# Two attention layers in one kernel: reordering the second phase's prologue

**Profiler page.** The page is one execution under the profiler, slowest core; times in us unless marked ns, Lnnn a source line. Parts: engine busy times, 40 slices in busy tenths (PEclk is TensorE's granted clock), DMA queues, the critical chain, the costliest instruction groups (busy, mean ns, idle before and its releaser), DMA issues. The chain is left out here.

```text
span 2810.7 us, 43888 instructions
## 1 busy us (share of the span) xinstructions
PE 2677.0 (95%) x13890; PEld 1947.2 (69%) x13890; DVE 1829.2 (65%) x3276; ACT 1223.1 (44%) x2040; POOL 1344.7 (48%) x598
## 2 busy tenths in 40 slices
PE   5899999999999999999999689999999999999997
PEld 3566666666656666666664478888888888888886
DVE  4666666666666665666664666676777767766673
ACT  2355555555555555555555323333333333333332
POOL 0266656666656666665666234334333333343332
PEclk9999999999999999999998799999999999999999
DMA  7556656665666566656653411111111111111100
GB/s 182 125 97 96 95 80 95 100 99 78 99 99 100 78 99 98 97 80 96 96 80 58 147 35 50 49 49 49 49 46 48 47 40 41 42 49 47 36 30 31
DMA packets 114915, 211.44 MB, mean 75 GB/s; under 512 B 12408, under 2 KB 14508, under 8 KB 114876
## 3 DMA queue, kind: packets, MB, share of 16 engines
q1 hardware_dynamic: 78012, 143.81, 22.1%
q10 hardware_dynamic: 36864, 67.13, 18.0%
HBM read 74.87 MB, written 34.18 MB: 39 GB/s over the span
## 5 line engine op out<-in xcount | busy, mean ns | idle before, releaser
L877 DVE TENSOR_REDUCE negmax<-max_bank 128x1 f32<-128x512 f32 x1024 | 681.5, 687 | 320.0 <-PE max_bank L504 318.4
L743 ACT ACTIVATE probs<-exp_bank 128x512 f32<-128x512 f32 x1024 | 586.9, 597 | 520.0 <-PE exp_bank L519 463.9
L282 POOL TENSOR_TENSOR probs_sum<-probs_sum,probs 128x2048 f32<-128x2048 f32 x126 | 581.0, 4611 | 73.6 <-ACT probs L743 69.3
L282 POOL TENSOR_TENSOR probs_sum<-probs 128x2048 f32<-128x2048 f32 x63 | 288.4, 4578 | 572.8 <-ACT probs L743 572.8
L519 PE MATMUL exp_bank<-q_stack,k_stack 100*128 100x512 f32 x1024 | 433.7, 433 | 23.7 <-ACT probs L743 23.1
L504 PE MATMUL max_bank<-k_stack,q_stack 98*128 98x512 f32 x1024 | 423.5, 418 | 23.7 <-DVE negmax L877 18.8
L519 PEld LDWEIGHTS exp_bank<-q_stack,k_stack 100*128 100x128 f32 x1024 | 194.2, 190 | 168.1 <-ACT probs L743 89.3
L504 PEld LDWEIGHTS max_bank<-k_stack,q_stack 98*128 98x128 f32 x1024 | 193.2, 190 | 144.5 <-issue 58.8
L1498 POOL TENSOR_TENSOR sT_lo<-silu,sT_hi 128x512 fp32r<-128x512 f32 x128 | 173.2, 1374 | 174.6 <-DVE sT_hi L1613 174.6
L530 PE MATMUL y_bank<-probs,v_sb 128*32 128x512 f32 x2048 | 249.9, 606 | 0.0
L1279 PE MATMUL b_work<-ident,area 128*128 128x128 f32 x1536 | 192.8, 280 | 27.7 <-DVE area L1582 14.1
(11 more groups left out here) (203 smaller groups left out, 5284.1 us busy)
## 6 DMA issues: line engine op xcount, KB each, us to landing
q_stack<-q_stage ACTq DMA_DIRECT2D x128, 256.0 KB
k_stack<-k_stage ACTq DMA_DIRECT2D x128, 256.0 KB
x_sb<-in_x SPq DMA_DIRECT2D x16, 1024.0 KB, 5.6
q_stack<-q_stage SPq DMA_DIRECT2D x64, 256.0 KB
k_stack<-k_stage SPq DMA_DIRECT2D x64, 256.0 KB
yT_scratch<-y_stage SPq DMA_DIRECT2D x64, 256.0 KB
area<-yT_scratch SPq DMA_DIRECT2D x16, 1024.0 KB, 5.0
area<-in_x SPq DMA_DIRECT2D x64, 256.0 KB, 2.8
```

Of the source, the lines that this page charges most:

```text
L282: eng.tensor_tensor(probs_sum[:, :, :], so_far, probs[:, mt, :, :], ALU.add).then_inc(probs_added, 1)
L743: act.activation(probs[:, mt, j, :], exp_bank[k % 2][:, :], ACT.Exp).then_inc(exp_done, 1)
L877: dve.tensor_reduce(negmax[:, m:m + 1], max_bank[m % 2][:, :], AXX, ALU.max, negate=True).then_inc(max_done, 1)
```

**Timings so far.**

| what | value |
|---|---|
| time, median of 3 runs | 2807.4 us (2806.84 to 2807.41) |
| profiled execution, its own time | 2812.55 us |
| its span | 2810.7 us, mean granted clock 0.983 |
| TensorE busy | 2677.0 us, 95% of the span |
| VectorE busy | 1829.2 us, 65% |
| ScalarE, GpSimd busy | 1223.1 us, 1344.7 us |

**Reference program.**

```python
# layer 0, per batch row (16 rows, T = 512, D = 512, H = 16): phase one makes y
y = softmax((ln(x) @ q_w + q_b) . (ln(x) @ k_w + k_b)) @ (ln(x) @ v_w + v_b)
h = silu(layer_norm(y, sb_norm_w, sb_norm_b) * (1 + scale) + shift) @ out_w + out_b
x = x + h
# layer 1, per batch row (H = 8): all in phase two, as is the second half of layer 0
xn = _ln(x, ln_w, ln_b)
q = xn @ Wq + bq
k = xn @ Wk + bk + (1.0 - src_mask) * -1000000.0
q = softmax(q, axis=feature of a head);  k = softmax(k, axis=position)
v = (xn @ Wv + bv) * src_mask
att = einsum('bnhd,bnhl->bhdl', k, v);   y = einsum('bnhd,bhdl->bnhl', q, att)
hh = silu(_ln(y, ln2_w, ln2_b) * (1.0 + scale) + shift) @ W_out + b_out
x = x + hh
```

**Modification.** Loads: the weight of v and the row of out0 go ahead of x; q's weight and the other rows follow. Each row and each split has a semaphore of its own. VectorE normalises y0 before it splits out0; it splits v after X, and q and out1 inside the first iteration, between the last maximum of k and the first addition of v; the bias row of v is added right after C's statistics. TensorE makes the value bias product between S and C, takes the first tile of C part by part as the low parts of silu come, starts the first K tile part by part as the parts of x1 come, and waits for each split where it is first used.

```diff
-        rows_in = sem("rows_in")
+        row_in = {n: sem(f"row_{n}_in") for n in rows}
...
-        w_hi_done, w_split = {n: sem(f"b_w{n}_hi_done") for n in WEIGHTS}, sem("b_w_split")
+        w_hi_done, w_split = ({n: sem(f"b_w{n}_{what}") for n in WEIGHTS} for what in ("hi_done", "split"))
...
             load_weight("k", k_w)
+            load_weight("v", v_w)
...
+            load_row("out0", out0_b)
             for tt in range(TT):
                 load_x(0, tt)
-            for n, v in (("out0", out0_b), ("q", q_b), ("v", v_b), ("out1", out1_b)):
-                sp.dma_start(rows[n][:, :], v.partition_broadcast(P)).then_inc(rows_in, DMA)
+            load_weight("q", q_w)
+            load_row("v", v_b)
             load_mask_bias(0)
-            load_weight("v", v_w)
-            load_weight("q", q_w)
+            load_row("q", q_b)
+            load_row("out1", out1_b)
             load_weight("out1", out1_w)
...
-            def three_passes(out, lhs, rhs):
+            def three_passes(out, lhs, rhs, wait_part=None):
                 for kt in range(KT):
+                    if wait_part:
+                        wait_part(kt)
...
             def C(kind, b, count):
-                pe.wait_ge(sT_lo_done, count)
+                if kind != "start":
+                    pe.wait_ge(sT_lo_done, count)
+
+                def silu_part(kt):
+                    pe.wait_ge(sT_lo_done, kt + 1)
+
                 for tt in range(TT):
-                    by_position(kind, b, "C", tt, sT, weights("out0"))
+                    by_position(kind, b, "C", tt, sT, weights("out0"), silu_part if kind == "start" and tt == 0 else None)
...
             def K(kind, b):
-                wait_x1T(pe, kind, b)
+                if kind != "first":
+                    wait_x1T(pe, kind, b)
+
+                def x1T_part(kt):
+                    wait_read(pe, "start", 0, "X", kt)
+
                 for g in range(NG):
-                    by_feature(kind, b, "K", g, weights("k"), x1T)
+                    by_feature(kind, b, "K", g, weights("k"), x1T, x1T_part if kind == "first" and g == 0 else None)
...
             S("start", 0, 0)
-            pe.wait_ge(w_split, 1)
-            C("start", 0, KT)
             pe.wait_ge(lnb_rep_done, 1)
             bias_product("v", att_bank)
+            pe.wait_ge(w_split["out0"], 1)
+            C("start", 0, KT)
             pe.wait_ge(bias_done, 1)
             bias_product("q", sums_bank)
             X("start", 0, 0)
-            pe.wait_ge(bias_done, 3)
-            pe.wait_ge(w_split, len(WEIGHTS))
+            pe.wait_ge(w_split["k"], 1)
 
             def iteration(kind, b):
                 K(kind, b)
                 if kind != "first":
                     L(kind, b, b - 1)
+                else:
+                    pe.wait_ge(w_split["v"], 1)
                 V(kind, b, (0, 1))
+                if kind == "first":
+                    pe.wait_ge(bias_done, 3)
+                    pe.wait_ge(w_split["q"], 1)
...
             iteration("first", 0)
+            pe.wait_ge(w_split["out1"], 1)
...
+            def bias_row(n, i):
+                dve.wait_ge(row_in[n], DMA)
+                dve.wait_ge(bias_made, 2 + i)
+                dve.tensor_tensor(rows[n][:, :], (att_bank, sums_bank)[i][:, :], rows[n][:, :], ALU.add).then_inc(bias_done, 1)
...
             A("start", 0, 0)
+            normalise("y0", 0, yn, yn)
             low_of_w("out0")
-            normalise("y0", 0, yn, yn)
...
             highs_of_silu("start", 0, "S")
             low_of_w("k")
-            low_of_w("v")
             C("start", 0, 0)
-            low_of_w("q")
+            bias_row("v", 0)
             normalise("x1", 0, x_sb, x1hat)
             for kt in range(KT):
                 X("start", 0, 0, kt)
-            low_of_w("out1")
-            dve.wait_ge(rows_in, 4 * DMA)
-            for i, n in enumerate("vq"):
-                dve.wait_ge(bias_made, 2 + i)
-                dve.tensor_tensor(rows[n][:, :], (att_bank, sums_bank)[i][:, :], rows[n][:, :], ALU.add).then_inc(bias_done, 1)
-            dve.wait_ge(bias_done, 3)
+            low_of_w("v")
+            bias_row("q", 1)
 
             def iteration(kind, b):
...
                 k_max(kind, b, NG - 1)
-                if kind != "first":
+                if kind == "first":
+                    low_of_w("q")
+                    low_of_w("out1")
+                    dve.wait_ge(bias_done, 3)
+                else:
                     highs_of_silu(kind, b, "L")
```

More of the change, by code:

```diff
@@ L1197, in _, with load_row @@
             load_weight("k", k_w)
+            load_weight("v", v_w)
+            def load_row(n, v):
+                sp.dma_start(rows[n][:, :], v.partition_broadcast(P)).then_inc(row_in[n], DMA)
+            load_row("out0", out0_b)
             for tt in range(TT):
                 load_x(0, tt)
-            for n, v in (("out0", out0_b), ("q", q_b), ("v", v_b), ("out1", out1_b)):
-                sp.dma_start(rows[n][:, :], v.partition_broadcast(P)).then_inc(rows_in, DMA)
+            load_weight("q", q_w)
+            load_row("v", v_b)
             load_mask_bias(0)
-            load_weight("v", v_w)
-            load_weight("q", q_w)
+            load_row("q", q_b)
+            load_row("out1", out1_b)
             load_weight("out1", out1_w)
@@ L1260, in _, with by_position, by_feature @@
             x1T, sT = (x1T_hi, x1T_lo), (sT_hi, sT_lo)
-            def by_position(kind, b, what, tile, actT, w):
+            def by_position(kind, b, what, tile, actT, w, wait_part=None):
                 out = take(kind, b, what, tile)
                 three_passes(out, lambda a, kt: actT[a][:, kt, tile * P:(tile + 1) * P],
-                             lambda c, kt: w[c][:, kt, :])
-            def by_feature(kind, b, what, tile, w, actT):
+                             lambda c, kt: w[c][:, kt, :], wait_part)
+            def by_feature(kind, b, what, tile, w, actT, wait_part=None):
                 out = take(kind, b, what, tile)
                 three_passes(out, lambda a, kt: w[a][:, kt, tile * P:(tile + 1) * P],
-                             lambda c, kt: actT[c][:, kt, :])
+                             lambda c, kt: actT[c][:, kt, :], wait_part)
             def turn(kind, b, what, tile, src):
@@ L1519, in _ @@
             low_of_silu(0)
-            pool.wait_ge(rows_in, 4 * DMA)
+            pool.wait_ge(row_in["out0"], DMA)
             bias_x(0)
             inverse_deviation("x1", 0)
+            pool.wait_ge(row_in["out1"], DMA)
             pool.wait_ge(bias_made, 3)
@@ L1662, in low_of_w @@
                 low_of_weight(dve, w_raw[n], None if n in ("out0", "out1") else shared.lnw, w_hi[n], w_lo[n],
-                              w_hi_done[n], w_split)
+                              w_hi_done[n], w_split[n])
+            def bias_row(n, i):
+                dve.wait_ge(row_in[n], DMA)
+                dve.wait_ge(bias_made, 2 + i)
+                dve.tensor_tensor(rows[n][:, :], (att_bank, sums_bank)[i][:, :], rows[n][:, :], ALU.add).then_inc(bias_done, 1)
             dve.tensor_copy(lnb_rep[:, :, :], shared.lnb.unsqueeze(2).broadcast_to([P, KT, P])).then_inc(lnb_rep_done, 1)
             A("start", 0, 0)
+            normalise("y0", 0, yn, yn)
             low_of_w("out0")
-            normalise("y0", 0, yn, yn)
             dve.wait_ge(bias_made, 1)
```

**Forecast.** Between the two phases' loops no engine was taken as saturated: one chain runs through all, and TensorE waits. Terms 4.2 + 6.7 + 2.2 - 1.9 = 11.2 us gave 2796.3 us, range 2793 to 2800.5 us.

**Outcome.** About level: a run takes 0.34% less time than it did.

The changed kernel takes 2798.44 us (median of 7 runs, 2797.14 to 2800.69) against 2807.41 us (7 runs, 2806.84 to 2808.77): 9.0 us less, a ratio of 0.9966 with a 95% interval of 0.9956 to 0.9976. The forecast was 2796.3 us, with 2793 to 2800.5 us around it.

The account below looks back on a forecast made before the run.

Parts of the forecast that it names:

- a gain that reaches the end whole: Behind the prologue between the two phases' loops: the loops are the same, so the 11.2 us gain should reach the end.
- S itself should start some 0.9 us earlier: At S: normalising no longer waits for the out0 split; 0.9 us, counted in the first term's 4.2 us.
- fills that idle time, and keeps TensorE warm: Between S and C: value bias product (4.3 us) fills 5.10 us idle; C takes 10.9 us; 15.2 in place of 18.5.
- The step from C to K: Behind C: q split leaves the path, 1.2 us; K starts after x1's first low part, about 5.5 us; together 6.7.
- no long gap before K: Before K: TensorE has no long gap, so K and V's 72 products come in 16.4 us, not 18.55.
- K and V at full clock: In K and V: 72 products take 16.4 us, not 18.55 us, a gain of 2.2 us.
- the paying back in front of the next A: Before next A: q and out1 splits precede the first value addition; of 4.8 us, V work hides all but 1.9.
- The strongest way to no gain: TensorE at half clock through product and K (2.8, 2 us lost), moved splits stretched 4.8 us; leaves about 1.5, 2806 us.
- The four terms: Between the phases' loops: S to C 4.2, C to K 6.7, K and V 2.2, paid back 1.9; together 11.2 us.

**Why the prediction was right, and where its steps were not.**

The stages named here are those of the first batch row, in this order: S turns the normalised y for silu, C is the out0 product, X turns the normalised x1, K and V are layer 1's projections, and A, with its division, opens the next row, whose S follows. The front part of the change is the order of loads, normalising y0 before the out0 split, the value bias product between S and C, and C's first tile part by part. The back part is the later places of the weight splits and TensorE's narrower waits from K on.

**The main cause** is what TensorE waits for in front of the first K tile. Before, it waited for all five weight splits, both bias rows and all four parts of x1; VectorE made the out1 split and two row additions, 3.6 us, in the meantime, TensorE stood idle for over 5 us, and its granted clock fell: K then began at 0.50. The first K product in the timeline of the kernel before, and the stretch of K's first ten products:

```profile
1620.32 0.80 PE L1253 MATMUL b_work<-x1T_hi,b_wk_hi 128*128 128x512 f32 x1 [5.50 <-DVE row_q L1684]
...
1620.32:1624.50 4.18, 4.18 (x10) 3.35 (x11) 0.00 (x0) 0.00 (x0) 0.00 (x0) 0.50 0.00 0
```

Now K waits for the split of k and, part by part, for x1. With the front part of the change in place and VectorE's splits at their old places, the kernel took 2806.9 us when TensorE waited in front of K as before, and 2800.0 us when it waited only for what it reads. That is 6.8 us of the 9.0, and 7.7 us of 9.3 in the traces. Moving the splits off VectorE's way is worth 1.3 us more in the traces. The front part alone brought nothing clear of the noise (2806.9 against 2808.1 us), but it is worth 3.5 us in the traces once K no longer waits: with the back part alone the kernel took 2803.2 us, with both 2798.4 us. So the share of a move depends on which others are already made; what the narrower waits give without the front part and without the moved splits was not measured.

**The direction, and a gain that reaches the end whole, were right.** The argument was that one chain runs through all engines here and that the loops behind it do not change. The next S transposes start 9.34 us earlier, and from there to the end the profiles before and after differ by 0.5 us.

**"S itself should start some 0.9 us earlier" failed.** Normalising y0 no longer waits for the out0 split, but S starts 18.3 us into the phase as before. TensorE must first finish the k bias product, which can start only when the weight of k has landed. The two profiles, timeline of the k bias product before and after:

```profile
1577.01 4.14 PE L1379 MATMUL b_sums_bank<-b_cols,area 128*128 128x1 f32 x32 [1.02 <-DMA area<-in_L_cond_Wk]
...
1572.40 6.96 PE L1397 MATMUL b_sums_bank<-b_cols,area 128*128 128x1 f32 x32 [1.12 <-DMA area<-in_L_cond_Wk]
```

In the one profile before it ran at a granted clock of 0.86, and S waited for the normalising. In the profile after it ran at 0.50 and ended last: VectorE had y0 ready 16.9 us into the phase, some 1.5 us before TensorE was free. It took 6.96 us in all six experiments too, also with the old order of split and normalising, where S began 18.5 us into the phase. So a second chain, the weight of k and its bias product, holds S where it was, whatever the shortened one does. Why the product ran faster in the one profile before stays open.

**That the value bias product "fills that idle time, and keeps TensorE warm"** described the trace, but the product is not what C needs to end earlier. The term itself came out, partly by luck: C ends 3.96 us earlier, 4.2 us were forecast, and the missing 0.9 us of S were made up by a product that ran wholly at the upper level (3.51 us, not 4.3) and hid fully. But with the product put back behind C the kernel took 2797.4 us, and C ended at the same place. Taking C's first tile part by part, which the prediction does not name, uses the same idle time, and it is enough by itself: C then starts behind S on the first low part of silu, at a granted clock of 1.00. The prediction's sum even needs it, as it lets C start right behind the product: the fourth low part ended 1.4 us after C's start in the kernel after. The product without C by parts was not run; by that trace, C would start some 1.4 us later (an estimate). With both undone, and with the old loads and the old order of split and normalising, C ended 4.0 us later again. The prediction gave the credit to a move that the other makes unnecessary; behind C the same product fills the gap in front of X instead, and the next S came 0.6 us earlier.

**The step from C to K was sized at 6.7 us and measured 5.5 us**, because the prediction took X at full clock. TensorE rests 2.4 us between the q bias product and X, and X's stretch shows a granted clock of 0.53 against 1.00 before: 3.54 us for 16 transposes, not 1.97. With two matmuls made twice in that gap, X took 1.97 us at 1.00, the step gave 6.7 us, and the kernel took 2796.6 us. The prediction said that TensorE has no long gap before K, and priced only K and V by it. The Trainium skill, "TensorE: Matmul & The Clock Gate", Part 1, section "What's actually happening", says that "the default state is throttled, and activity releases the throttle"; these traces agree, with X at half clock after its gap, and at full clock when work fills it. The Trainium skill, "TensorE: Matmul & The Clock Gate", section "Wait — 56ns, not 53.3ns?", gives 426.7 ns start to start for a 512-column product at the lower level and about 215.7 ns at the upper one; the cold C products of the kernel before stand 0.43 us apart, which agrees, the warm ones here 0.227 us (10.92 us for 48), a little more than the page has.

**K and V at full clock, 2.2 us forecast, gave 1.9 us** (18.55 to 16.68 us), and **the paying back in front of the next A, 1.9 us forecast, was 2.1 us**: from V's end to the division 2.95 us, against 0.83 us before. The two moved splits stood for 5.1 us in the chain, where the prediction took 4.8 us. The strongest way to no gain, TensorE cold through the product and through K and the moved splits stretched under GpSimd's work, did not come in any part: the product and K ran at 1.00 and 0.99, and the q and out1 splits took 2.73 and 2.49 us with GpSimd idle.

In sum 4.0 + 5.5 + 1.9 - 2.1 = 9.3 us in the profiles, where 11.2 us were forecast; 9.0 us were timed. The four terms missed by 0.2, 1.2, 0.3 and 0.2 us, all to the same side; the 1.2 us, the largest, came back when X was kept at full clock. The sum of 11.2 us taken from 2807.4 us is 2796.2 us, where the forecast says 2796.3.

**What to carry to other kernels.**

In a prologue, give each consumer a wait for exactly what it reads, and for the part that it reads first; one counter over many producers makes the first consumer pay for the last producer. Before crediting one of several moves made together, look for another in the same change that uses the same idle time, and undo one at a time: the front and the back part here were worth 0.4 and 5.8 us alone, and 9.3 us together. When a chain is shortened, check every gap of TensorE that is left or new, as one of 2.4 us cost time here, and price the stage behind it at both levels of the clock.

**What the runs showed of the hardware that was not expected.**

A gap of 2.4 us was enough for X to run at half clock: its stretch shows 0.53 after 2.44 us without work, and 1.00 after 0.56 us. A gap of 1.61 us between X and K, in the kernel whose K waits for all four parts of x1, left K's start at 1.00. Behind the transposes of a cold X, K runs at full clock: in the kernel with VectorE's splits at their old places X showed 0.50 after a gap of 5.73 us, and K, right behind it, 1.00.

Splits of one shape cost very different times by what GpSimd does meanwhile. VectorE, timeline of the kernel after, the splits of k and v:

```profile
1584.89 6.87 DVE L80 SCALAR_TENSOR_TENSOR b_wk_lo<-area,b_cols,b_wk_hi 128x512 fp32r<-128x512 f32 x4
...
1607.98 2.73 DVE L80 SCALAR_TENSOR_TENSOR b_wv_lo<-area,b_cols,b_wv_hi 128x512 fp32r<-128x512 f32 x4
```

Four instructions of one shape take 6.87 us while GpSimd makes low parts of silu and adds the bias to x, and 2.73 us while it is idle. DMA traffic, which also ran during the first, does not look like the reason: the out0 split of the same kernel, a plain subtraction of two such tensors, took 2.49 us with GpSimd idle and the DMA engines at a share of 1.04, and the out1 split, the same operation, took 2.49 us at a share of 0.00. At its old place ahead of C's additions the split of v took 4.80 us, so the later place also saves 2.07 us of VectorE's time. The Trainium skill, "SBUF — State Buffer", section "SBUF: two separate sides", calls the port pair that VectorE and GpSimd share "an exclusive lock, not a bandwidth split", which a VectorE operation with two SBUF inputs takes against a GpSimd operation that reads SBUF; the split has two such inputs, and its two durations agree with that.
